# Scan stage of a six-layer kernel: raw stores of bf16 parts, 120-row exponent products, three state buffers, exponentials in runs of eight

## Time and profile before

| | |
|---|---|
| time, median of 3 | 1645.05 us |
| profiled execution | 1653.65 us, span 1651.6 us, mean granted clock 0.825 |
| PE, DVE, ACT, POOL busy | 83%, 63%, 58%, 39% of the span |
| scan loop, exponent products (L868) | 2048, 136.5 us busy |
| scan loop, input products (L881) | 1024, 120.9 us busy |
| scan loop, state times C (L895) | 2048, 123.9 us busy |
| scan loop, exponentials (L1149) | 256, 244.5 us busy, idle before them 116.4 us, nearly all for L868 |
| scan loop, POOL products (L1387) | 126, 223.4 us busy, idle before them 194.9 us |

### The profile page before, as it was taken

The page is one execution under the profiler, slowest core; times in us unless marked ns, Lnnn a source line. Parts: engine busy times, 40 slices in busy tenths (PEclk is TensorE's granted clock), DMA queues, the critical chain, the costliest instruction groups (busy, mean ns, idle before and its releaser), DMA issues.

```text
span 1651.6 us, 30294 instructions
## 1 busy us (share of the span) xinstructions
PE 1370.3 (83%) x11160; PEld 917.5 (56%) x11160; DVE 1037.8 (63%) x2050; ACT 958.5 (58%) x1507; POOL 649.1 (39%) x520
## 2 busy tenths in 40 slices
PE   4889996699999987889999996714888888877998
PEld 2667774344444434657666774413666666655676
DVE  5887766877777755786675445513666666665533
ACT  4667773166666676767675442534677677653433
POOL 2756656711222003756553002503566666661000
PEclk9999998699999997999999998755555555557999
DMA  4100000000000000010000000134111101110000
GB/s 139 53 25 1 0 1 1 1 1 2 2 0 1 1 1 26 26 53 1 0 1 1 1 0 0 21 69 73 46 26 25 25 22 25 31 53 1 1 0 25
DMA packets 34316, 32.20 MB, mean 19 GB/s; under 512 B 24200, under 2 KB 27672, under 8 KB 32536
## 3 DMA queue, kind: packets, MB, share of 16 engines
q1 hardware_dynamic: 34200, 30.64, 7.5%
HBM read 24.81 MB, written 5.82 MB: 19 GB/s over the span
## 4 chain that ended last, share of the span: by engine, by line
PE 56%; DVE 14%; ACT 13%; issue 8%; SPq 5%; POOL 2%; DMA 1%; DVEq 0%; POOLq 0%; ACTq 0%
PE ps L595 12%; PE ps L672 7%; PE ps L895 7%; PE ps L682 7%; ACT arena L1149 6%; PE ps L787 4%; PE ps L750 4%; PE ps L868 3%; PE ps L770 3%; DVE maxima L1667 3%; ACT hr L1038 2%; DVE xn L1468 2%; SPq L505 2%; PE ps L881 1%; SPq L499 1%
## 5 line engine op out<-in xcount | busy, mean ns | idle before, releaser
L1149 ACT ACTIVATE arena<-ps 128x512 f32<-128x512 f32 x256 | 244.5, 1080 | 116.4 <-PE ps L868 116.1
L1387 POOL TENSOR_TENSOR arena<-arena 128x512 f32<-128x512 f32 x126 | 223.4, 1793 | 194.9 <-PE ps L895 83.8
L1667 DVE TENSOR_REDUCE maxima<-ps 128x1 f32<-128x512 f32 (+3 forms) x320 | 190.3, 633 | 59.4 <-PE ps L753 39.9
L868 PE MATMUL ps<-arena 12*128 12x64 bf16 x2048 | 136.5, 236 | 101.0 <-DMA arena<-dt_parts 52.8
L595 PE MATMUL ps<-xp,wup 128*128 128x512 f32 (+1 forms) x768 | 207.8, 418 | 13.9 <-ACT hr L1038 10.0
L1411 POOL TENSOR_TENSOR hr<-arena,hr 128x512 fp32r<-128x512 f32 x128 | 173.7, 1363 | 93.8 <-ACT hr L1038 93.6
L595 PE MATMUL ps<-hr,wdn 128*128 128x512 f32 x768 | 201.3, 412 | 8.8 <-DVE hr L1570 7.3
L1104 ACT ACTIVATE arena<-ps 128x1024 f32<-128x1024 f32 (+1 forms) x192 | 150.5, 812 | 73.2 <-PE ps L770 37.0
L1038 ACT ACTIVATE arena<-ps 128x512 f32<-128x512 f32 x256 | 162.5, 635 | 51.0 <-PE ps L595 50.6
L868 PEld LDWEIGHTS ps<-arena 12*128 12x128 bf16 x2048 | 103.7, 121 | 157.1 <-ACT arena L1149 77.1
L595 PEld LDWEIGHTS ps<-xp,wup 128*128 128x128 f32 x768 | 148.3, 200 | 64.3 <-POOL wup L1398 16.4
(11 more groups left out here) (206 smaller groups left out, 2162.6 us busy)
## 6 DMA issues: line engine op xcount, KB each, us to landing
arena<-up_dram SPq DMA_DIRECT2D x16, 256.0 KB, 2.9
arena<-dn_dram SPq DMA_DIRECT2D x16, 256.0 KB, 3.2
arena<-up_dram SPq DMA_DIRECT2D x2, 1024.0 KB, 4.9
arena<-dn_dram SPq DMA_DIRECT2D x2, 1024.0 KB, 7.8
b_parts<-arena SPq DMA_DIRECT2D x16, 96.0 KB
dt_parts<-arena SPq DMA_DIRECT2D x8, 192.0 KB
u_parts<-arena SPq DMA_DIRECT2D x16, 96.0 KB
arena<-dt_parts SPq DMA_DIRECT2D x32, 48.0 KB
```

Of the source, the lines that this page charges most:

```text
L868: mm = e.matmul(ps[:, 4 + n % 2, j * 64:(j + 1) * 64], aw[32 * r:32 * r + KR, g0 + j, :], dts[k % 2][32 * r:32 * r + KR, g0 + j, :, th * T ...
L1149: e.activation(to.rearrange("p t m d -> p d m t"), ps[:, 4 + n % 2, :].rearrange("p (d m t) -> p d m t", d=DBK, t=TU), ACT.Exp, scale=-1.0 ...
L1387: e.tensor_tensor(hs[:, t % 2, cols], decay[:, u % 2, t4 * W + cols.start:t4 * W + cols.stop], hs[:, 1 - t % 2, cols], ALU.mult).then_inc( ...
L1667: e.tensor_reduce(maxf[:, at_max[0]:at_max[-1] + 1:max(1, at_max[-1] - at_max[0])], ps[:, n % 2, 0:ng * w].rearrange("p (g k) -> p g k", g ...
```

```diff
-GD = D // RG
+DG = 10
+NDG = -(-D // DG)
+TI = 4
+NI = NSTEP // TI
...
-        hs = carve(2 * W).rearrange("p (s n) -> p s n", s=2)
-        aw = carve(GD * P // 2).bitcast(BF16).rearrange("p (g n) -> p g n", n=P)
+        aw = carve(D * P // 2).bitcast(BF16).rearrange("p (d n) -> p d n", n=P)
+        decayf = [carve(TU * W) for _ in range(2)]
+        hsf = [carve(W) for _ in range(3)]
...
-                def store_b(k):
-                    for m2 in range(2):
-                        p0 = m2 * CHUNK + k * TC
-                        sp.dma_start(scratch["b"][k][:, :, m2::2].rearrange("a b h t n -> t a (b h) n"),
-                                     bparts[p0:p0 + TC].rearrange("t a i c n -> t a i (c n)")).then_inc(parts_out, 16)
...
-                for k in range(1, NC):
-                    store_dt(k)
-                    store_u(k)
-                sp.wait_ge(parts_out, 16 * 5 * NC)
-                fetch(1)
...
+                def fetch_inputs(k):
+                    for r in range(RG):
+                        m2, hh = r // 2, r % 2
+                        for c0, na in RUNS:
                             rows = slice(32 * r + 2 * c0, 32 * r + 2 * c0 + 2 * na)
+                            for to, name, a0, landed in ((usf, "u", 0, u_in), (bsf, "b", NPART - na, b_in)):
+                                of = scratch[name][m2, TI * k:TI * (k + 1), a0:a0 + na, :, hh, :]
+                                sp.dma_start(to[k % 2][rows].rearrange("p (t n) -> p t n", t=TI),
+                                             of.rearrange("t a b n -> (a b) t n")).then_inc(landed[k % 2], 16)
+
+                def fetch_dt(k):
+                    for dg in range(DG):
+                        ng = len(range(dg, D, DG))
+                        for c0, na in RUNS:
+                            r0 = KR * dg + 2 * c0
+                            sp.dma_start(dts[k % 2][r0:r0 + 2 * na, 0:ng, :],
+                                         scratch["dt"][dg::DG, k, 0:2 * na, :].rearrange("g r n -> r g n")
+                                         ).then_inc(dt_in[k % 2], 16)
+
+                sp.wait_ge(SC["b_split"], NTB)
+                sp.dma_start(scratch["b"].rearrange("m t a b h n -> (m t) a (b h n)"), bparts).then_inc(b_out, 16)
+                sp.wait_ge(SC["dt_cast"], NPART * NTB)
+                for c0, na in RUNS:
+                    sp.dma_start(scratch["dt0"][:, 2 * c0:2 * c0 + 2 * na, :],
+                                 dtparts[:, 0, 0:na].rearrange("p a b n -> p (a b) n")).then_inc(dt0_out, 16)
+                sp.wait_ge(SC["u_cast"], NPART * NTB)
+                for m2 in range(2):
+                    sp.dma_start(scratch["u"][m2, 0:TI].rearrange("t a b h n -> t a (b h n)"),
+                                 uparts[m2 * CHUNK:m2 * CHUNK + TI]).then_inc(u0_out, 16)
...
+                sp.dma_start(scratch["dt"].rearrange("d k r n -> d (k r n)"),
+                             dtparts.rearrange("p k a b n -> p (k a b n)")).then_inc(dt_out, 16)
...
+                fetch_inputs(0)
+                for m2 in range(2):
+                    sp.dma_start(scratch["u"][m2, TI:CHUNK].rearrange("t a b h n -> t a (b h n)"),
+                                 uparts[m2 * CHUNK + TI:(m2 + 1) * CHUNK]).then_inc(u_out, 16)
+                sp.wait_ge(u_out, 16 * 2)
+                fetch_inputs(1)
...
             for j in range(DBK):
-                mm = e.matmul(ps[:, 4 + n % 2, j * 64:(j + 1) * 64], aw[32 * r:32 * r + KR, g0 + j, :],
-                              dts[k % 2][32 * r:32 * r + KR, g0 + j, :, th * TU:(th + 1) * TU], start=True, stop=True)
+                d = q * DBK + j
+                nk = KR * min(DG, D - d // DG * DG)
+                of = dts[k % 2][0:nk, d // DG, :].rearrange("p (m t) -> p m t", t=TC)
+                mm = e.matmul(ps[:, 4 + n % 2, j * 64:(j + 1) * 64], aw[0:nk, d, :],
+                              of[:, :, th * TU:(th + 1) * TU], start=True, stop=True)
...
-            to = decay[:, u % 2, :].rearrange("p (t m d) -> p t m d", t=TU, d=D)[:, :, :, d0:d0 + DBK]
-            e.activation(to.rearrange("p t m d -> p d m t"),
-                         ps[:, 4 + n % 2, :].rearrange("p (d m t) -> p d m t", d=DBK, t=TU), ACT.Exp,
+            to = decayf[u % 2].rearrange("p (t m d) -> p t m d", t=TU, d=D)[:, :, :, d0:d0 + DBK]
+            e.activation(to, ps[:, 4 + n % 2, :].rearrange("p (d m t) -> p t m d", d=DBK, t=TU), ACT.Exp,
                          scale=-1.0).then_inc(SC["decay_ready"], 1)
...
-                if t >= 2:
-                    e.wait_ge(SC["y_done"], t - 1)
+                if t >= 3:
+                    e.wait_ge(SC["y_done"], t - 2)
```

More of the change, by code:

```diff
@@ L218, in build @@
[L218 to L225, removed]
+        stage_b = stage_f.bitcast(BF16)
+        usf = [stage_b[:, n * TI * 4 * D:(n + 1) * TI * 4 * D] for n in (0, 2)]
@@ new lines, in build @@
+        bsf = [stage_b[:, n * TI * 4 * P:(n + 1) * TI * 4 * P] for n in (1, 3)]
+        us = [f.rearrange("p (t m d) -> p t m d", m=4, d=D) for f in usf]
+        bs = [f.rearrange("p (t m n) -> p t m n", m=4, n=P) for f in bsf]
+        dts1 = xn[:].rearrange("p i d -> p (i d)")[:, 0:NDG * NM * TC // 2]
+        dts = [f.bitcast(BF16).rearrange("p (g n) -> p g n", g=NDG) for f in (dts0, dts1)]
+        ut = xnT[:]
+        yT = xnT[:]
+        zt, xd, soft, lof = [decayf[0][:, n * T:(n + 1) * T] for n in range(4)]
@@ new lines, in build @@
+        xr = zt.rearrange("p (i d) -> p i d", d=D)
+        loT = lof[0:RANK].rearrange("p (k t) -> p k t", k=4)
+        uparts, bparts = [decayf[1][:, n * NPART * T // 2:(n + 1) * NPART * T // 2].bitcast(BF16).rearrange(
+            "p (a n) -> p a n", a=NPART) for n in range(2)]
+        urest = decayf[1][:, NPART * T:NPART * T + T]
+        bfull = hsf[0]
+        dtparts = arena[:, top[0] - 2 * W:top[0] - 2 * W + NPART * T // 2].bitcast(BF16).rearrange(
+            "p (k a b n) -> p k a b n", k=NC, a=NPART, b=B)
@@ L240, in build @@
         x_final = sem("x_final")
-        parts_out = sem("parts_out")
+        u0_out = sem("u0_out")
+        u_out = sem("u_out")
+        dt0_out = sem("dt0_out")
+        b_out = sem("b_out")
+        dt_out = sem("dt_out")
         u_in = [sem("u_in0"), sem("u_in1")]
@@ L508, in store_dt @@
[L508 to L514, removed]
-                            rows = slice(32 * r + 2 * c0, 32 * r + 2 * c0 + 2 * na)
[L516 to L524, removed]
@@ L539, in _ @@
-                fetch(1)
[L540 to L545, removed]
+                            r0 = KR * dg + 2 * c0 + b
+                            sp.dma_start(aw[r0:r0 + 2 * na - 1:2, dg::DG, b * STATE:(b + 1) * STATE],
+                                         scratch["ap"][NPART - na:NPART, dg::DG, :]).then_inc(aw_in, 16)
@@ L546, in _ @@
+                fetch_dt(1)
+                for k in range(2, NI):
+                    sp.wait_ge(SC["in_done"], 3 * TI * (k - 1))
+                    fetch_inputs(k)
+                    if k % 2 == 0 and k // 2 + 1 < NC:
+                        sp.wait_ge(SC["spread_done"], 2 * BKU * (k // 2))
+                        fetch_dt(k // 2 + 1)
+                sp.wait_ge(SC["in_done"], 3 * NSTEP)
                 for dst, name in ((up1, "up1"), (dn1, "dn1")):
@@ L844, in attention_tensor, with dt_piece, dt_part @@
                 project(e, g, 2 + g)
[L846 to L853, removed]
+        def dt_piece(a, g, m2):
+            of = (soft if a else zt)[:, g * TB:(g + 1) * TB].rearrange("p (l m k t) -> p m k l t", l=4, m=2, t=TC)
+            return of[:, m2]
+        def dt_part(a, g, m2):
+            j0 = m2 * 8 + g % 2 * 4
+            return dtparts[:, :, a, g // 2, j0 * TC:(j0 + 4) * TC].rearrange("p k (l t) -> p k l t", t=TC)
         def unit_of(bank):
@@ L918, in scan_tensor, with steps_of @@
                          start=True, stop=True).then_inc(SC["lo_done"], 1)
[L919 removed]
+            def steps_of(g):
                 e.wait_ge(SC["loT_ready"], g + 1)
                 e.matmul(ps[:, g, :], dtw[:], loT[:, g, :], start=True, stop=True).then_inc(SC["dt_done"], 1)
[L923 to L926 removed]
@@ L927, in scan_tensor, with rows_b @@
-            mm.then_inc(SC["bc_done"], 1)
-            for h in range(2):
-                for b in range(B):
-                    mm = e.matmul(ps[64 * b:64 * b + 64, 6 + h, :], xpw[:, RANK + STATE:RANK + 2 * STATE],
-                                  ut[:, b * S + h * 512:b * S + (h + 1) * 512], start=True, stop=True)
-            mm.then_inc(SC["bc_done"], 1)
-            e.wait_ge(SC["z_ready"], 4)
+            def rows_b(g):
+                for i in range(TPB * g, TPB * (g + 1)):
+                    half = STATE * (1 - i // 8)
+                    mm = e.matmul(ps[:, 4 + g, i % TPB * P:(i % TPB + 1) * P], ut[:, i * P:(i + 1) * P],
+                                  xpb[:, half:half + P], start=True, stop=True)
+                mm.then_inc(SC["bc_done"], 1)
@@ new lines, in scan_tensor @@
```

(175 more changed lines are left out.)

175 lines of the change are left out of this document (55 added, 120 removed).

## The result

The kernel after takes 1549.32 us (median of four, 1545.19 to 1558.56) against 1647.24 us (median of four, 1643.73 to 1653.22) before: ratio 0.941, interval 0.9358 to 0.9462, 98 us less. The profiled execution has a span of 1543.1 us (1651.6 before) and a mean granted clock of 0.909 (0.825 before).

What follows compares the result with a forecast made beforehand. The prediction took TensorE, nearly full at a clock of 0.50, to bound the scan loop's step of about 5.8 us. Its sum was 1645 - 94 (loop) - 22 (preparation) = 1529 us, given as 1532 us, range 1495 to 1625.

Steps and rivals of the forecast that it cites:

- 94 us from the loop: Scan loop: a step falls from about 5.8 to 4.3 us, 1.5 less, over 63 steps 94 us.
- 22 us from the preparation: Ahead of the loop: few raw stores and small first fetches take back about 22 of about 49 us of transfers and issue.
- the length of a step: Scan loop at clock 1.00: bound by GpSimd's two products and VectorE, 3.6 us each, with waits between; 4.3 us reckoned.
- the third buffer: Scan loop: three state buffers take the product with C out of the ring of GpSimd's and VectorE's work; no size of its own.
- stops being a limit: ScalarE in the loop, four exponentials per step: runs of eight fall from 1080 ns towards 617 ns, ending its limit.
- TensorE's clock from 0.50 to 1.00: Exponent products in the loop: 120-row weights instead of 12 rows return the granted clock to 1.00; chance 65%.
- The forecast for a clock that stays: Whole kernel, clock still 0.50: only the preparation and ScalarE's waits are won, time near 1620 us.
- The strongest way to slower: Loop: clock stays, 120-row products lose overlap with input products, 0.6 us more per step, fetches eat preparation's gain; 1675 us.
- eight steps to be done by 1157 us: Start of the loop: eight steps, some 46 us, done by 1157 us, until when the loop stood for its second fetch.

## Why the prediction was right, and where it was not

The prediction said 1532 us, by 94 us from the loop and 22 us from the preparation; 1549.32 us was measured. The direction, and the length of a step (4.3 us said, 4.34 measured), came out. The 17 us between the two times lie in the loop's term: it measured 77 us, since a step before cost 5.67 us and not 5.8, so that each got 1.33 us shorter and not 1.5. The reasons within the loop were weighed wrongly, and the 4.3 us are in part luck: they were reckoned for a clock of 1.00, and the clock had a mean of 0.84.

**Main cause, missed in size: the order in which the exponentials read and write.** The prediction put the 94 us on the clock and on the third buffer, and said of the exponentials only that they would take about 617 ns (596 measured) and that ScalarE "stops being a limit", without a term of its own. The exponentials that write runs of eight features, 596 ns each where the old order took 1080 ns, are the largest part of the gain. With the old order put back alone into the kernel after it takes 1617.27 us, 68 us more; the 12 rows put back alone cost 31 us, the second state buffer alone 10 us. Put alone into the kernel before, runs of eight gain 35 us (1612.09 us). The page before showed the reason and I read past it: the loop's exponentials took 1080 ns where others of 512 columns took 599 to 685 ns, and the exponent products sat idle 44.2 us for them. A share of 70% busy on ScalarE did not mean slack, since TensorE fills two banks in turn and works in order. The change turned both the order of the reads from PSUM and that of the writes to SBUF; no run parts them, so it is not shown that the writes are what costs. The Trainium skill, page "SBUF — State Buffer", section "Door 1: The DMA port swizzle", says that accesses which cross to another 16-byte line of SBUF pay a penalty. The traces agree in kind: 1080 ns for elements written 8 KB apart, 596 ns for runs of 32 bytes; the size of the line is not shown by a run here.

**The clock: it rose, but not to 1.00, and it is worth less than was said.** The prediction said that 120 rows, in place of 12, in the exponent products would bring TensorE's clock from 0.50 to 1.00. With the 12-row products put back into the kernel after, the clock is 0.50 (1.2 GHz) through the whole loop though TensorE is busy for 92 us of 100; with 120 rows it has a mean of 0.84, moving between 0.50 and 1.00 (2.4 GHz). That run takes 1580.23 us, so the rows are worth 31 us, beside fast exponentials. Beside those in the old order, rows and third buffer together give only 9 us (1626.65 to 1617.27 us), and the clock is 0.67. The Trainium skill, page "TensorE: Matmul & The Clock Gate", section "What's actually happening", has the clock set by how busy the engine has been. The measurement parts from this reading: two kernels at 92% and 91% busy had 0.50 and 0.84. The rows made the difference, or the place of the products in the array that changed with them (four groups of rows, beside the input products); no run parts the two.

**The forecast for a clock that stays, "near 1620 us", left out two things of opposite sign.** It counted only the preparation and a few us of ScalarE's waits. With all else of the change, 12 rows and the clock at 0.50, the kernel takes 1580.23 us, 46 us less than with the new preparation alone (1626.65 us). These 46 us are the exponentials': at that clock and with 12 rows a step costs 5.09 us with two state buffers and with three. But the forecast was for 120 rows at a clock of 0.50, which no kernel had throughout, and there the lost overlap below comes on top: steps of 5.5 to 5.9 us over 63 steps would give, as an estimate, 1605 to 1630 us.

**The strongest way to slower, 1675 us, did not occur; its mechanism is in the trace, at a smaller size.** It had 120-row products no longer running beside the 12-row input products, with the clock at 0.50 throughout and 6.4 us a step; its own terms, 0.6 us more a step and nothing gained ahead of the loop, add up to some 1683 us rather than 1675. The clock rose, so the time fell. But the overlap is gone. Where the clock of the kernel after is at 0.50, one step takes TensorE 5.52 us without a gap (1215.27 to 1220.79 us), and two in the kernel with the f32 clearing take 5.79 and 5.87 us; with 12 rows at that clock TensorE is busy for 4.7 us a step (92.17 us of 100, steps of 5.09 us).

**The third state buffer** was counted within the 94 us. With two buffers the kernel takes 1559.74 us, so it is worth some 10 us, at the edge of what the intervals resolve.

**The preparation: 22 us said, 20 us measured** (1626.65 us with all of the loop as before and only the preparation new), but by luck: two errors cancel. The prediction took eight steps to be done by 1157 us, when the second fetch had landed; in the trace before, GpSimd's product of the fifth step waited 18.64 us and began at 1160.45 us, since TensorE makes the exponent products four steps ahead and stood at the second fetch. So more was to be won there: step 5 came 31.8 us earlier in that run's trace. And the clearing of the weights tile, moved into the mixture ahead, was not priced: it takes 13.75 us on GpSimd, a 32-column TENSOR_SCALAR of VectorE stands 14.93 us beside it, and the mixture ends 13.8 us later (1031.0 against 1017.25 us). The Trainium skill, page "SBUF — State Buffer", section "SBUF: two separate sides", has VectorE and GpSimd share a pair of ports that one instruction holds until it ends. The trace agrees: the stall ended with the clearing, and fell to 8.09 us when the tile was cleared as f32 in 6.92 us. Even so the kernel with that clearing took 1547.48 us, the same within the intervals: the loop started 7.8 us earlier, waited 5.4 us for the fetch of dt (1.0 us before that change of type) and had given back the rest by its last step.

**Sum by runs:** preparation 20 us (to 1626.65), then runs of eight and the third buffer, at a clock of 0.50, 46 us (to 1580.23), then 120 rows 31 us (to 1549.32). In the other order the same runs give 20 us, then 9 us for 120 rows and the third buffer (to 1617.27), then 68 us for runs of eight: the parts are worth more together than alone.

## What to carry to other kernels

Compare the mean of an instruction with others of its size first: one that takes 1080 ns where its like take 600 is worth a change of access order even if its engine is only 70% busy, above all where it passes two buffers to an engine that works in order. A TensorE that is 90% busy at half the clock may need more rows in its products rather than fewer of them. This pays only once nothing else holds it up (9 us beside slow exponentials, 31 us beside fast ones), and the products may lose their overlap by it. Work moved "off the path" onto GpSimd can still stop VectorE: look at what shares its time.

## What was not expected of the hardware

- The granted clock rose with products of 120 rows, all but 12 of them zero in the weights: 0.50 with 12 rows at 92.17 us busy of 100, mean 0.84 with 120 rows at 90.68 us, with the same number of exponent products and of columns in a step. The place of the products in the array changed too, so whether it is the rows is not parted.
- With 120 rows the clock is not steady. In the kernel after it fell from 1.00 to 0.50 between 1210 and 1212 us, and rose again at 1224 us, while TensorE was busy all the time from 1210 to 1226 us; ahead of the fall were 2 us with 1.10 us busy:

```profile
1206.00:1208.00 2.00, 1.88 (x60) 1.46 (x53) 2.00 (x3) 0.92 (x6) 1.92 (x2) 1.00 0.18 40
1208.00:1210.00 2.00, 1.10 (x23) 0.83 (x23) 1.82 (x3) 1.91 (x8) 1.86 (x2) 1.00 0.18 42
1210.00:1212.00 2.00, 2.00 (x44) 1.51 (x43) 0.00 (x0) 0.57 (x1) 0.00 (x0) 0.68 0.21 51
1212.00:1214.00 2.00, 2.00 (x32) 1.60 (x29) 1.14 (x1) 1.37 (x3) 1.09 (x1) 0.50 0.18 50
...
1224.00:1226.00 2.00, 2.00 (x40) 1.50 (x42) 1.46 (x2) 1.64 (x3) 0.08 (x1) 0.90 0.00 0
...
1228.00:1230.00 2.00, 1.10 (x23) 0.82 (x22) 1.82 (x3) 1.91 (x7) 1.87 (x2) 1.00 0.00 0
1230.00:1232.00 2.00, 2.00 (x60) 1.65 (x58) 0.00 (x0) 0.92 (x2) 0.00 (x0) 1.00 0.12 33
```

  The same pattern of idle time at 1228 us left the clock at 1.00 until it fell again between 1234 and 1236 us, so the idle time alone does not decide; what does stays open.
- GpSimd clears 8192 f32 elements in 6.92 us and the same bytes as 16384 bf16 in 13.75 us: the price goes by elements. While it clears, a TENSOR_SCALAR of VectorE (128x32) stands still, 14.93 and 8.09 us; the TENSOR_TENSORs ahead of it, beside the clearing of another tile, kept their 0.42 us.
